# Attention steps ordered batch first: unrolled steps, values product one key tile a step, projection and norms of a batch inside the next batch's steps

## The chip, the cores and the metric

One Trainium2 chip, one of its cores. The metric is the device time of one execution, in microseconds; the profile is of one execution more. Engines are named as in the profile: PE (TensorE), PEld (its weight loads), DVE (VectorE), ACT (ScalarE), POOL (GpSimd), SP (the queue that issues DMAs).

## The reference

A post-norm layer over x of 4 batches (B) by 512 tokens (N) by 128 (D): causal attention with 16 heads (H), whose keys and queries have the full width 128 and whose values have 8 columns each, then a mixture of 8 experts (E) with hidden width 512, of which each token takes the two best.

```python
y = jnp.einsum('bnd,hde->bhne', x, Wkqv) + bkqv[None, :, None, :]
k, q, v = y[..., :128], y[..., 128:256], y[..., 256:]
A = jnp.einsum('bhnd,bhmd->bhnm', q, k) / jnp.sqrt(128)   # causal mask
sa = jnp.einsum('bhnm,bhmd->bnhd', softmax(A), v).reshape(4, 512, 128)
x = _layernorm(x + sa @ Wp + bp)
logits = _ln(xf, router_ln_scale, router_ln_bias) @ router_w.T + router_b
# softmax, two best, renormalised: gates
ys_e = gelu(_ln(xf, scale_e, bias_e) @ w1_e.T + b1_e) @ w2_e.T + b2_e
x = _layernorm(x + sum_e gates[:, e] * ys_e)
```

All is float32. The kernel keeps that accuracy on PE by splitting an operand into a high and a low part in the format f32r and adding three products: `three` does hi*hi, lo*hi and hi*lo. A plain float32 product shows as two records in the profile, an f32r product as one.

## The kernel before

**Set-up.** For each head the product of query and key weights, M_h (129 columns with the key bias), is made on PE and split by ACT and DVE into `m_all`; `x_T` is split into `xt` (hi, lo). Nine jobs (n = 0 to 8) are followed by eight (n = J_V and up, L1124 on) that make the values of two token tiles each, with the 16 columns of the key-side constants, 144 columns: two plain products a tile. Into the eight are woven the first folds: `EARLY_PE`, `EARLY_DVE`.

**Attention steps.** A step g is one head and one batch; batch runs inside head, 64 steps. `attention_steps` emits steps -2 to 5 and the last ones in line and those between in a hardware loop of eight steps per turn, seven turns; with the lags, its back edges lie between step k = 13 and 14, 21 and 22, and so on. In step k, PE issues in this order: the row scores of g = k + 1 (`L1047`, four products of 512, 384, 256 and 128 columns into `ps_rows`, for the row maxima); every fourth step the values product of the head three steps back (`L1059`); every fourth step the four transposes of that product's output (`L1067`); the fold of g = k + 2 (t = M x, three products of 512 columns into `ps_t`); the scores of g = k (`L1034` to `L1036` and `L1095`). The scores are transposed, key tiles in the order 0, 1 with 3, 2, over three banks of `ps_sT` (1280 columns: key tile m meets 4 - m query tiles), and `L1095` adds the shift of each query by ones times `diag`.

The other engines follow one step behind or ahead. ACT: exp in two activations, the first bank (512 columns, `s_exp0`), then the other 768 (`s_exp`); scores(k) wait for the first before the first bank and for the second before the next; then `t_hi` of g = k + 2. DVE: four row maxima of g = k + 1 (`L826`) and `t_lo` of g = k + 2 (`L836`). POOL: the causal mask on the exponentials (`L573`), two small additions and `diag` (`L591`, `L592`).

The values product of a head takes its four batches at once, in four groups of 32 of PE's columns (9 used: 8 values and the row's sum), four key tiles, 16 products of 512 to 128 columns, in plain float32. ACT saves it, four transposes turn it, DVE divides (`L843`, `L846`) into `sa_all`. SP's queue copies M_h, the constants and the values of each head to fixed places (`m_cur`, `s_cur`, `v_cur`) so that the loop can name them.

**Joint.** When all heads are there: per batch, transposes of `sa_all` (A, `L1146`), projection (C, `L1153`), residual and moments on DVE (`L903`, `L888`, `L891`), the power for the router's norm on POOL (R, `L597`), z on DVE (Z, `L896`), its transposes (G, `L1159`) and split. They are written out by hand in tables: `AFTER_*` behind step 67, `UNIT_*` among the units of the first expert.

**Experts.** 128 units (expert, batch, chunk of 128 hidden units), in each the hidden product (three of 512 columns) three units ahead, gelu and hi part on ACT (0.69 and 0.63 us), lo part on DVE, second product. In the first expert's units stand also the router (J, `L1167`), the comparison of logits (DVE, `L922` to `L928`), the choice of experts (K, POOL, `L632` to `L647`), tanh (L, ACT) and gates (L, DVE), their transposes (M, `L1173`). Expert 0 ends with the gates of each batch (Y, POOL); the bias product (`L561`) of the next expert stands in POOL's queue at unit 2.

Of the kernel before, what the change touches and what calls it, by code (L numbers as in the profile page):

```python
# [16 lines left out]
BLK = JT * (JT + 1) // 2  # L33
SC = BLK * P
VS = 32
NP = 8
VC = H * DH + H
# [3 lines left out]

T_AT = {0: 0, 1: 4 * P, 3: 7 * P, 2: 8 * P}

R_AT = {3: (0, 0), 2: (1, 0), 0: (1, 3 * P), 1: (2, 0)}

# [12 lines left out]
class Step:  # L58


    def __init__(self, rounds, r):
        self.rounds, self.r = rounds, r

    def at(self, lag):

        return Step(self.rounds, self.r - lag)

    @property
    def g(self):
        return self.rounds * 8 + self.r  # L70

    @property
    def real(self):
        return not isinstance(self.rounds, int) or 0 <= self.g < G

    @property
    def b(self):
        return self.r % B

    @property  # L80
    def head(self):
        return self.rounds * 2 + self.r // B

    @property
    def half(self):

        return self.rounds + self.r // (2 * B)

    @property
    def parity(self):  # L90
        return (self.r // B) % 2


FIRST_STEP, LOOP_STEP, LAST_STEP = -2, 6, G + 3


def attention_steps(eng, emit, after, first=FIRST_STEP):

    for k in range(first, LOOP_STEP):
        emit(Step(0, k))  # L100
        after(k)
    rounds = G // 8 - 1
    with eng.Fori(0, rounds) as i:
        for r in range(LOOP_STEP, LOOP_STEP + 8):
            emit(Step(i, r))
    for r in range(LOOP_STEP, LAST_STEP - 8 * rounds + 1):
        emit(Step(rounds, r))
        after(8 * rounds + r)
# [8 lines left out]

def post_ln_layer(nc, x, xT_in, wkT_in, wqT_in, wv_in, wp_in, columns, rows, elb, w1, w1T_in, w2T_in, out):
    f32, f32r = mybir.dt.float32, mybir.dt.float32r
    bf16, f16 = mybir.dt.bfloat16, mybir.dt.float16  # L120
# [6 lines left out]
    with ctx:  # L127
# [25 lines left out]
        sa_all = sb("sa_all", [P, NT, D], f32)  # L153

# [9 lines left out]

        saT = sb("saT", [P, 2, N], f32)
# [32 lines left out]

        setup = ExitStack()
        wkT = sb("wkT", [D, H, D + 1], f32, setup)  # L200
        bias_prod = sb("bias_prod", [P, H], f32, setup)
        vc32 = sb("vc32", [P, VC], f32, setup)
        sb("gap", [P, 2 * SC - H * (D + 1) - H - VC], f32, setup)
        wqT = sb("wqT", [D, H, D], f32, setup)
# [1075 lines left out]
```

## Time and profile before

| | us |
|---|---|
| median of 3 runs | 547.63 (544.4 to 549.52) |
| the profiled execution | 549.13, its span 547.4, mean granted clock 0.973 |
| PE busy | 516.4 (94%) |
| DVE busy | 356.2 (65%) |
| ACT busy | 334.6 (61%) |
| POOL busy | 293.4 (54%) |

The span is from the first to the last instruction. A record of PE includes the time in which its columns run through the array, so records overlap, and what a product costs PE is the distance to the start of the next. A granted clock of 1.00 is 2.4 GHz, 0.50 is 1.2 GHz.

### The profile page before, as it was taken

Reading aid. Unit: us, or ns where it says so; the run is one execution under the profiler, and the core shown is the slowest. Engines: PE = TensorE matmul, PEld = TensorE weight load, DVE = VectorE, ACT = ScalarE, POOL = GpSimd, SP = SyncE. Lnnn points to the kernel's source line nnn. Section 1 sums busy time; section 2 is a strip of 40 time slices with the busy share of each in tenths; the row PEclk is TensorE's granted clock in tenths of the full one; section 3 lists DMA queues with packets and bytes.
Section 4 is the critical chain, followed back from the end, with each engine's and each line's share of the span. In section 5 each row is a group of like instructions: output and inputs, shape, how many; then the busy total and the mean of one; then the engine's idle time right before and its main releaser. Section 6 shows DMA issues by size and latency. Waiting matters only on the chain.

```text
span 547.4 us, 10048 instructions
## 1 busy us (share of the span) xinstructions
PE 516.4 (94%) x3044; PEld 427.6 (78%) x3044; DVE 356.2 (65%) x964; ACT 334.6 (61%) x517; POOL 293.4 (54%) x530
## 2 busy tenths in 40 slices
PE   4999999999999999999999966999999999999992
PEld 4988888988898889888988845887787888887781
DVE  5566556555565556555655617886889878778876
ACT  2225545554445544555455432769999999999983
POOL 1446556555655565556555612677793343527734
PEclk9799999999999999999999996989999999999996
DMA  8710000000000000000000001005503304311002
GB/s 284 210 49 2 31 30 1 29 29 29 0 29 29 29 3 26 29 29 13 17 29 19 0 2 57 2 2 119 174 11 124 136 0 134 106 30 77 0 2 77
DMA packets 22840, 27.42 MB, mean 50 GB/s; under 512 B 3712, under 2 KB 16256, under 8 KB 22048
## 3 DMA queue, kind: packets, MB, share of 16 engines
q1 hardware_dynamic: 22528, 26.08, 14.8%
q10 hardware_dynamic: 288, 1.05, 0.6%
q8 instruction: 11, 0.18, 0.1%
q14 instruction: 13, 0.11, 0.1%
HBM read 19.72 MB, written 1.11 MB: 38 GB/s over the span
## 4 chain that ended last, share of the span: by engine, by line
PE 87%; DVE 4%; ACT 2%; issue 2%; POOL 2%; DMA 1%; POOLq 0%; DVEq 0%; SPq 0%; ACTq 0%
PE ps_sT L1036 13%; PE ps_sT L1035 13%; PE ps_sT L1034 13%; PE ps_sT L1095 7%; PE ps_rows L1047 7%; PE bank L1059 7%; PE bank L1034 6%; PE bank L1036 5%; PE bank L1035 5%; PE bank L1067 1%; PE ps_rows L1167 1%; DMA wkT<-in_wkT 1%; DVE h_lo L993 1%; PE ps_rows L1034 1%; PE ps_rows L1036 1%
## 5 line engine op out<-in xcount | busy, mean ns | idle before, releaser
L826 DVE CUSTOM_DVE_ANT_0 saT<-ps_rows,causal_row 128x128 bf16<-128x128 f32 (+3 forms) x256 | 110.4, 488 | 91.2 <-PE ps_rows L1047 76.6
L993 DVE TENSOR_TENSOR h_lo<-h,h_hi 128x512 fp32r<-128x512 f32 x128 | 101.8, 802 | 33.4 <-ACT h_hi L795 32.2
L724 ACT ACTIVATE p<-ps_sT,p_bias 128x512 f32<-128x512 f32 x64 | 44.0, 687 | 113.4 <-PE ps_sT L1095 113.4
L573 POOL TENSOR_SCALAR_AFFINE_SELECT p<-p 128x256 f32<-128x256 f32 x128 | 49.0, 407 | 96.0 <-ACT p L725 96.0
L795 ACT ACTIVATE h_hi<-h 128x512 fp32r<-128x512 f32 x128 | 81.0, 633 | 4.1
L1035 PE MATMUL ps_sT<-t_lo,xt_hi 128*128 128x512 f32 (+3 forms) x256 | 82.4, 322 | 0.0
L1036 PE MATMUL ps_sT<-t_hi,xt_lo 128*128 128x512 f32 (+3 forms) x256 | 82.3, 321 | 0.0
L691 POOL TENSOR_TENSOR acc<-acc,y_g 128x512 f32<-128x512 f32 x27 | 45.1, 1670 | 63.9 <-DVE y_g L1017 63.7
L1034 PE MATMUL ps_sT<-t_hi,xt_hi 128*128 128x512 f32 (+3 forms) x256 | 78.9, 308 | 0.4 <-ACT p L724 0.4
L1095 PE MATMUL ps_sT<-diag,onesr 128*128 128x512 f32 (+1 forms) x192 | 71.9, 374 | 0.0
L591 POOL TENSOR_TENSOR diag<-ident,shift 128x512 fp32r<-128x512 f32 x64 | 66.6, 1040 | 5.0
L836 DVE SCALAR_TENSOR_TENSOR t_lo<-bank,s_cur,t_hi 128x512 fp32r<-128x512 f32 x60 | 44.9, 748 | 28.0 <-ACT t_hi L738 28.0
L725 ACT ACTIVATE p<-ps_sT,p_bias 128x768 f32<-128x768 f32 x64 | 57.1, 892 | 0.0
L1035 PEld LDWEIGHTS ps_sT<-t_lo,xt_hi 128*128 128x128 f32 x256 | 48.1, 188 | 8.6
L1034 PEld LDWEIGHTS ps_sT<-t_hi,xt_hi 128*128 128x128 f32 x256 | 48.3, 189 | 6.3 <-issue 0.8
L1034 PE MATMUL ps_sT<-h_hi,w_hi 128*128 128x512 f32 x128 | 51.1, 400 | 0.5 <-DVE h_lo L993 0.4
L1036 PE MATMUL ps_sT<-h_hi,w_lo 128*128 128x512 f32 x128 | 51.3, 401 | 0.0
L1036 PEld LDWEIGHTS ps_sT<-t_hi,xt_lo 128*128 128x128 f32 x256 | 48.3, 189 | 2.8
L1035 PE MATMUL ps_sT<-h_lo,w_hi 128*128 128x512 f32 x128 | 50.3, 393 | 0.0
L1047 PE MATMUL ps_rows<-xt_hi,t_hi 128*128 128x512 f32 (+3 forms) x256 | 48.1, 309 | 1.3 <-DVE s_all L876 1.3
L792 ACT ACTIVATE h<-bank,b_s 128x512 f32<-128x512 f32 x64 | 43.9, 686 | 7.6 <-PE bank L1036 6.0
L738 ACT ACTIVATE t_hi<-bank,s_cur 128x512 fp32r<-128x512 f32 x60 | 41.4, 690 | 8.0 <-PE bank L1036 8.0
(172 smaller groups left out, 1025.4 us busy)
## 6 DMA issues: line engine op xcount, KB each, us to landing
gate_b<-gates_by_expert SPq DMA_DIRECT2D x6, 1024.0 KB, 4.7
v_cur<-v_all SPq DMA_DIRECT2D x16, 256.0 KB, 2.3
w_raw<-in_w1T SPq DMA_DIRECT2D x8, 256.0 KB, 5.1
w_raw<-in_w2T SPq DMA_DIRECT2D x8, 256.0 KB, 5.6
w_rows<-in_w SPq DMA_DIRECT2D x8, 256.0 KB, 5.9
gate_b<-gates_by_expert SPq DMA_DIRECT2D x8, 256.0 KB, 4.0
m_cur<-m_all SPq DMA_DIRECT2D x15, 128.0 KB, 2.0
wkT<-in_wkT SPq DMA_DIRECT2D x2, 516.0 KB, 7.1
```

The costliest lines, as they stand in the source:

```text
L573: ins = pool.affine_select(out=view, in_=view, compare_op=ALU.is_ge, fill=0.0, base=0, pattern=[[0, 2], [1, P]], channel_multiplier=-1)
L591: pool.tensor_tensor(diag[q][:, 0:JT, :], ident_b, shift[:, q, :].unsqueeze(2).to_broadcast([P, JT, P]), ALU.mult)
L691: pool.tensor_tensor(acc[:, tokens], acc[:, tokens], y_g[:, unit.tile % 2, :], ALU.add).then_inc(s_acc, 1)
L725: act.activation(p32[:, s.r % NP, N:SC], sT[:, N:SC], ACT.Exp, bias=p_bias[:], scale=float(D) ** -0.5).then_inc(s_exp, 1)
L795: act.activation(h_hi[:, v.r % NH, :], h32[:, v.r % NH, :], ACT.Copy).then_inc(s_hhi, 1)
L826: ins = dve.tensor_tensor_reduce(row_scratch[:, bk, at:at + n], ps_rows[:, bk, at:at + n], causal_row[:, N - n:N], 1.0, 2 * MASKED, ALU.ad ...
L993: dve.tensor_tensor(h_lo[:, v.r % NH, :], h32[:, v.r % NH, :], h_hi[:, v.r % NH, :].bitcast(f32), ALU.subtract).then_inc(s_hlo, 1)
L1034: pe.matmul(dst, lhs[0], rhs[0], start=start, stop=False)
L1035: pe.matmul(dst, lhs[0], rhs[1], start=False, stop=False)
L1036: return pe.matmul(dst, lhs[1], rhs[0], start=False, stop=stop)
L1047: ins = pe.matmul(ps_rows[:, bk, at:at + (j + 1) * P], t_s[0][:, s.r % 4, j * P:(j + 1) * P], xt[0][:, s.b * N:s.b * N + (j + 1) * P], sta ...
L1095: ins = pe.matmul(sT[:, T_AT[m]:T_AT[m] + n], onesr[:], tiles[:, m * P:m * P + n], start=False, stop=True)
```

## The change

Batch now runs outside and head inside: `batch_of(g) = g // 16`. The order of heads within a batch (`HEAD_AT`) puts two of them, eight apart, into the same group of 32 columns: the values of one stand in columns 0 to 8 of its 32, of the other in 9 to 17, the rest zero (`v_all` is zeroed whole), and both accumulate into `ps_o`. So eight heads of one batch fill `ps_o`, and the save, the transposes and the division come once for eight steps (O0, O1), not once for four. The values product of four steps (a quad) is cut into four pieces, one key tile m each, at steps 5 + 4n + m: four products, one for each group of columns. The last quad's stand behind the steps (`P`), with the last piece of the one before (`X`).

All 64 steps are written out; the loop, the per-head copies (`m_cur`, `s_cur`, `v_cur`) and their DMAs go. `t_s` has three buffers, not four. exp is one activation over 1280 columns, and scores(k) wait for all of exp(k-1). The row maxima take j = 1 first, whose bank (`spare_bank`, the third of `ps_rows`) then serves, between fold and scores of the same step, the stages of the batch before, at steps 16 b + 13 (O0), 21 (O1), 22 (A), 23 (C), 24 (S, the moments, with R on POOL), 25 (Z), 26 (G). Stages that would fall behind step 63, all of batch 3 but O0, stand in the first expert's units (E saves `ps_o` on DVE, N3 is its O1). The values' set-up products are `three` with split weights `vc`, 144 columns. The arrangement of banks and the tables of the first expert change. The text below is cut: what is left out are declarations, the same bodies under another name, and the removed lines that it replaces.

```diff
-def attention_steps(eng, emit, after, first=FIRST_STEP):
-    for k in range(first, LOOP_STEP):
-        emit(Step(0, k))
-        after(k)
-    rounds = G // 8 - 1
-    with eng.Fori(0, rounds) as i:
-        for r in range(LOOP_STEP, LOOP_STEP + 8):
-            emit(Step(i, r))
...
+MID_AT = {}
+for _b in range(B):
+    for _at, _name in ((13, "O0"), (21, "O1"), (22, "A"), (23, "C"), (24, "S"), (25, "Z"), (26, "G")):
+        if 16 * _b + _at < G:
+            MID_AT.setdefault(16 * _b + _at, []).append((_name, _b))
...
+def piece_at(k):
+    n = (k - 5) // 4
+    return (n, (k - 5) % 4) if k >= 5 and n < G // 4 else None
...
-        AFTER_PE = {67: ["A0", "C0", "A1", "C1", "G0", "A2", "C2", "A3"]}
-        UNIT_PE = {-3: ["C3"], -2: ["G1"], -1: ["J0"], 1: ["J1"], 3: ["G2"], 4: ["J2"], 6: ["G3"],
-                   8: ["J3", "M0"], 11: ["M1"], 14: ["M2"], 17: ["M3"]}
-        UNIT_ACT = {-2: ["G1"], 3: ["G2"], 5: ["L0"], 6: ["G3"], 8: ["L1", "M0"], 11: ["M1", "L2"],
-                    14: ["M2", "L3"], 17: ["M3"]}
+        UNIT_PE = {-2: ["X"], 0: ["P", "N3"], 1: ["A3"], 2: ["J0", "C3"], 3: ["J1"], 4: ["J2"], 5: ["G3"], 7: ["J3"],
+                   8: ["M0"], 11: ["M1"], 12: ["M2"], 16: ["M3"]}
+        UNIT_ACT = {1: ["A3"], 5: ["G3", "L0"], 8: ["L1", "M0"], 9: ["L2"], 11: ["M1"], 12: ["M2"], 13: ["L3"], 16: ["M3"]}
+        UNIT_DVE = {-3: ["E"], -2: ["N3"], 2: ["J0", "C3", "S3"], 3: ["J1"], 4: ["J2", "Z3"], 5: ["G3"], 6: ["L0"], 7: ["J3"],
+                    9: ["L1"], 10: ["L2"], 14: ["L3"]}
+        UNIT_POOL = {2: ["R3", "K0"], 4: ["K1"], 6: ["K2"], 8: ["K3"], 11: ["Y0"],
+                     14: ["Y1"], 15: ["Y2"], 18: ["Y3"], 20: ["F0"], 24: ["F1"]}
...
@@ POOL @@
+            spread_shift(0)
+            for k in range(G):
+                if k >= 1:
+                    mask_probabilities(k - 1)
+                if k + 1 < G:
+                    spread_shift(k + 1)
+                for name, b in MID_AT.get(k, []):
+                    if name == "S":
+                        both_inv_std(b)
+                if k == 56:
+                    first_bias_product(0)
+            mask_probabilities(G - 1)
...
@@ ACT @@
+            def exp(g):
+                act.wait_ge(s_sT, g + 1)
+                if g % 4 == 0:
+                    wait(act, s_pv, g - 4)
+                act.activation(p32[:, g % NP, :], sT, ACT.Exp, bias=p_bias[:], scale=float(D) ** -0.5).then_inc(s_exp, 1)
+            for k in range(G):
+                if k >= 13 and (k - 13) % 8 == 0:
+                    save_half((k - 13) // 8)
+                if k >= 1:
+                    exp(k - 1)
+                if k + 2 < G:
+                    save_t_hi(k + 2)
+                for name, b in MID_AT.get(k, []):
+                    if name == "A":
+                        copy_saT(b, spare_bank)
+                    elif name == "G":
+                        z_hi(b, spare_bank)
...
@@ DVE, set-up job n = J_V + i @@
+                    if i == 1:
+                        save_t_lo(0)
+                    elif i == 3:
+                        save_t_lo(1)
+                    elif i == 4:
+                        row_maxima(0)
...
@@ DVE @@
+            for k in range(G):
+                if k + 1 < G:
+                    row_maxima(k + 1)
+                if k + 2 < G:
+                    save_t_lo(k + 2)
+                for name, b in MID_AT.get(k, []):
+                    mid(k, name, b)
+                for at, job in ((56, w1_hi), (57, w1_lo), (59, w2_lo), (60, hidden_bias)):
+                    if k == at:
+                        job(0, 0, 0)
...
@@ PE @@
+            def values(n, m):
+                b, quad = n // 4, n % 4
+                if m == 0:
+                    pe.wait_ge(s_mask, 4 * n + 4)
...
+                w = (JT - m) * P
+                for a in range(4):
+                    g = 4 * n + a
+                    ins = pe.matmul(ps_o[a * VS:(a + 1) * VS, m * P:N], v_all[:, head_of(g), b * JT + m, :],
+                                    p32[:, g % NP, T_AT[m]:T_AT[m] + w], start=(m == 0 and quad % 2 == 0), stop=(m == JT - 1 and quad % 2 == 1))
+                ins.then_inc(s_pv, 1)
+            def spare_work(k, name, b):
+                if name in ("S", "Z"):
+                    return
+                pe.wait_ge(s_spare, k + 2)
...
+            def spare_bank_free(k):
+                for name, b in MID_AT.get(k - 1, []):
+                    if name in ("O0", "O1"):
+                        pe.wait_ge(s_sa, 2 * b + int(name[1]) + 1)
+                    elif name == "A":
+                        pe.wait_ge(s_saT, b + 1)
+                    elif name == "C":
+                        pe.wait_ge(s_xpre, b + 1)
+                    elif name == "G":
+                        pe.wait_ge(s_zlo, b + 1)
+            def step(k):
+                if k + 1 < G:
+                    spare_bank_free(k)
+                    row_scores(k + 1)
+                if piece_at(k):
+                    values(*piece_at(k))
+                if k + 2 < G:
+                    fold(k + 2)
+                for name, b in MID_AT.get(k, []):
+                    spare_work(k, name, b)
+                scores(k)
...
@@ PE, set-up job n = J_V + i @@
-                        for part in range(2):
-                            ins = pe.matmul(bk[:, a * 256:a * 256 + VC], xt[part][:, t * P:(t + 1) * P].bitcast(f32), vc32[:],
-                                            start=(part == 0), stop=(part == 1))
+                        ins = three(bk[:, a * 256:a * 256 + VC], [w[:, t * P:(t + 1) * P] for w in xt], [w[:] for w in vc])
+                    if i == 1:
+                        pe.wait_ge(s_sact, act_done(J_B))
+                        fold(0)
+                    elif i == 3:
+                        fold(1)
+                        row_scores(0)
```

## Rows read from the trace of the kernel before

**Rows 1.** The busy tenths of PE and ACT in 40 slices of 13.7 us

```profile
PE   4999999999999999999999966999999999999992
ACT  2225545554445544555455432769999999999983
```

**Rows 2.** Stages; length, busy us by engine, granted clock, DMA share, GB/s

```profile
0.00:34.13 34.13, 24.89 (x150) 24.06 (x151) 19.34 (x56) 7.96 (x17) 9.23 (x21) 0.90 0.63 199
34.13:318.90 284.77, 284.34 (x1932) 237.69 (x1930) 160.32 (x597) 141.83 (x204) 161.77 (x378) 1.00 0.06 22
318.90:342.40 23.50, 13.48 (x90) 10.32 (x89) 10.84 (x40) 6.54 (x10) 4.77 (x9) 0.78 0.11 33
342.40:378.80 36.40, 36.06 (x196) 30.05 (x196) 29.04 (x61) 27.54 (x48) 27.52 (x50) 0.95 0.16 31
378.80:535.00 156.20, 155.47 (x674) 124.28 (x673) 128.92 (x180) 146.81 (x230) 84.59 (x64) 1.00 0.22 73
357.90:361.30 3.40, 3.40 (x10) 2.53 (x9) 2.35 (x4) 2.44 (x5) 2.84 (x8) 0.50 0.00 0
```

**Rows 3.** The chain, starts of row scores in some steps; start us, us, what

```profile
84.58 0.59 PE ps_rows L1047 x4
88.38 0.59 PE ps_rows L1047 x4
92.19 0.58 PE ps_rows L1047 x4
...
98.46 0.58 PE ps_rows L1047 x4
...
102.71 0.59 PE ps_rows L1047 x4
```

**Rows 4.** Timeline of PE and its weight loads around one values product

```profile
255.22 0.75 PE L1047 MATMUL ps_rows<-xt_hi,t_hi 128*128 128x512 f32 x4
...
255.90 0.16 PEld L1059 LDWEIGHTS bank<-p,v_cur 128*32 128x32 f32 x8
256.36 0.13 PEld L1059 LDWEIGHTS bank<-p,v_cur 128*32 128x32 f32 x4 [0.30 <-issue]
256.79 0.13 PEld L1059 LDWEIGHTS bank<-p,v_cur 128*32 128x32 f32 x4 [0.30 <-issue]
257.11 0.13 PEld L1059 LDWEIGHTS bank<-p,v_cur 128*32 128x32 f32 x4 [0.19 <-issue]
257.43 0.56 PEld L1059 LDWEIGHTS bank<-p,v_cur 128*32 128x32 f32 x12 [0.19 <-issue]
258.19 0.19 PEld L1034 LDWEIGHTS bank<-xt_hi,m_cur 128*128 128x128 f32 x1 [0.20 <-issue]
```

**Rows 5.** Timeline of PE, last projection and first hidden product

```profile
341.47 1.13 PE L1153 MATMUL ps_sT<-wp_s,saT 128*128 128x128 f32 x8 [0.78 <-ACT saT L748]
342.36 0.47 PE L1034 MATMUL bank<-xt_hi,w_hi 128*128 128x512 f32 x1
```

**Rows 6.** Timeline, exp after the scores, and scores after exp

```profile
247.61 0.75 PE L1047 MATMUL ps_rows<-xt_hi,t_hi 128*128 128x512 f32 x4
247.81 0.69 ACT L724 ACTIVATE p<-ps_sT,p_bias 128x512 f32<-128x512 f32 x1 [1.82 <-PE ps_sT L1095]
...
248.40 0.89 ACT L725 ACTIVATE p<-ps_sT,p_bias 128x768 f32<-128x768 f32 x1
...
315.38 0.69 ACT L724 ACTIVATE p<-ps_sT,p_bias 128x512 f32<-128x512 f32 x1 [1.54 <-PE ps_sT L1095]
...
316.22 0.47 PE L1034 MATMUL ps_sT<-t_hi,xt_hi 128*128 128x512 f32 x1 [0.43 <-ACT p L724]
```

**Rows 7.** One line's instructions; ns min/median/max, first and last start

```profile
L1132 PE MATMUL ps_sT<-vc,xt_hi x24: 286/286/447, 22.7 to 30.9; 128*128 128x144 f32 x24
```

**Rows 8.** POOL's first and last operation of the choice, as rows 7

```profile
L632 POOL TENSOR_TENSOR pair_eq<-pair_eq,order x4: 675/1015/1125, 348.6 to 370.7; 128x256 bf16<-128x256 bf16 x4
L647 POOL TENSOR_TENSOR margin<-logits,half_sum x4: 239/426/657, 355.0 to 376.5; 128x32 f32<-128x32 f32 x4
```

More of the change, by code:

```diff
@@ L55 @@
 R_ALL = R_RB + E
[L58 to L94, printed above, removed]
[L97 to L108 removed]
+LAST_STEP = G - 1
+MID_AT = {}
[3 more added lines that the diff above has]
+            MID_AT.setdefault(16 * _b + _at, []).append((_name, _b))
 def wait(eng, sem, value):
@@ L664, in do @@
                 mid[name[0]](int(name[1]))
-            def after(k):
-                for name in AFTER_POOL.get(k, []):
-                    do(name)
             pool.wait_ge(s_x_in, 16)
@@ L1141, in _, with fold, row_scores @@
-            pe.wait_ge(s_sdve, dve_done(JOBS - 1))
+            def fold(g):
+                wait(pe, s_tlo, g)
+                b, h = batch_of(g), head_of(g)
+                three(ps_t[:], [m_all[:, h, i, :] for i in range(2)], [w[:, b * N:(b + 1) * N] for w in xt]).then_inc(s_t, 1)
+            def row_scores(g):
+                b = batch_of(g)
+                pe.wait_ge(s_thi, g + 1)
+                if g == 0:
+                    pe.wait_ge(s_sdve, dve_done(J_B))
+                wait(pe, s_max, g)
+                for j in reversed(range(JT)):
+                    bk, at = R_AT[j]
+                    ins = pe.matmul(ps_rows[:, bk, at:at + (j + 1) * P], t_s[0][:, g % TB, j * P:(j + 1) * P],
+                                    xt[0][:, b * N:b * N + (j + 1) * P], start=(at == 0), stop=(j != 2))
+                ins.then_inc(s_rows, 1)
@@ new lines, in scores @@
+            def scores(g):
+                b = batch_of(g)
+                pe.wait_ge(s_tlo, g + 1)
+                if g == 0:
+                    pe.wait_ge(s_sdve, dve_done(JOBS - 1))
+                wait(pe, s_exp, g)
+                tiles = diag[g % 2][:].rearrange("p j n -> p (j n)")
+                for key_tiles in ((0,), (1, 3), (2,)):
+                    for m in key_tiles:
+                        n = (JT - m) * P
+                        q0 = m * P
+                        three(sT[:, T_AT[m]:T_AT[m] + n], [w[:, b * N + q0:b * N + q0 + P] for w in xt],
+                              [w[:, g % TB, q0:N] for w in t_s], start=(m == key_tiles[0]), stop=False)
+                    if 0 in key_tiles:
+                        pe.wait_ge(s_diag, g + 1)
+                    m = key_tiles[0]
+                    n = sum(JT - m for m in key_tiles) * P
+                    ins = pe.matmul(sT[:, T_AT[m]:T_AT[m] + n], onesr[:], tiles[:, m * P:m * P + n], start=False, stop=True)
+                ins.then_inc(s_sT, 1)
@@ L1211, in unit_step @@
             def unit_step(unit):
                 work_between(unit, UNIT_PE, LAST_PE, mid)
-                if isinstance(unit.rounds, int) and unit.u == -1:
-                    pe.wait_ge(s_xpre, B)
+                if isinstance(unit.rounds, int) and unit.u == -3:
+                    pe.wait_ge(s_tlo, G)
+                if isinstance(unit.rounds, int) and unit.u == -2:
+                    pe.wait_ge(s_exp, G - 1)
                 v = unit.ahead(W2_LAG)
```

597 lines of the change are left out of this document (277 added, 320 removed).

## The prediction

> **What bounds the kernel now.** I read the slices of the span first [rows 1]: TensorE (PE) stands at 9 from slice 2 to slice 23, drops to 6 in the slice around 330 us, and is full again to the end, while ScalarE (ACT) rises to 9 only in the second half. Then the busy times by stage [rows 2]. Five stages are to be seen: set-up (34.1 us), the attention steps (284.8 us, PE busy 284.3), a joint of 23.5 us in which PE is busy 13.5 us at a mean clock of 0.78, the first expert (36.4 us) and the other seven. So in the steps nothing but PE counts. In the later experts PE and ACT are both nearly full (155.5 and 146.8 of 156.2 us).
>
> What a step costs comes from the chain, by the starts of the four row-score products [rows 3]. 84.58 to 88.38 to 92.19 are plain steps: 3.81 us. 92.19 to 98.46 holds the values product of a head: 6.27 us, so that product costs 2.46. 98.46 to 102.71 holds the four transposes of its output: 4.25, so 0.44. A head is four steps, 18.13 us. The engines beside PE have room: in the 284.8 us DVE is busy 160.3, POOL 161.8 and ACT 141.8 [rows 2]. The step with the loop's back edge at its end (88.38 to 92.19) and the one before it, without, last the same, so I cost unrolling itself at nothing. The Trainium skill (Runtime: NRT & Kernel Launch, Instruction fetch mechanics) says that a taken branch to code outside the fetched window stalls the fetch; by it six back edges would be saved; this trace shows no such stall, and the sum takes none.
>
> **The values product, four pieces in place of one block.** The arithmetic stays: 59 pieces in the steps, one (X) and one full block (P) behind them. But a piece is a change of shape on PE, from 128 columns of weights to four groups of 32 and back. The loads of the block show the price [rows 4]: they start in fours at 255.90, 256.36, 256.79, 257.11, 257.43, that is one pass of 512 columns each 0.43, of 384 each 0.32; two passes per key tile (128 products appear as 512 records). With 256 and 128 columns in proportion the passes sum to 2.16 us. The block costs 2.46, so 0.30 is lost once per block: about 0.09 before it (255.22 to 255.90 is 0.68, against 0.59 from row scores to fold in a plain step), the rest behind it, as the fold's weights are loaded only at 258.19, 0.11 after the last pass could give way, and its second product is late by 0.06, with 0.03 at the first pass. A loss that sits at entry and exit doesn't depend on length, so pieces cost 1.16, 0.94, 0.74 and 0.52 for key tiles 0 to 3: 3.36 per round in place of 2.46. Fourteen full rounds and three pieces are 49.9 us against 15 blocks at 36.9: **+13.0**. Bounds: 0 if a changeover hides, +13 as read; below nothing is excluded, since the passes remain.
> The Trainium skill (TensorEngine Tiling (Array Packing), Key Properties) says that changing the tiling mode, not merely the tile, drains TensorE. By that, the trace agrees with its 0.30 us, each piece pays, and the term is the +13.0; were it not so, 0.
>
> **Output transposes, once per eight heads-of-a-batch.** 15 lots of 0.44 before scores(63) become 7 at 0.42 to 0.44: **-3.4**.
>
> **Projection and z of batches 0 to 2, now inside steps.** Per batch: A four transposes at 0.42 as above, C the projection 0.89 (341.47 to 342.36, full clock [rows 5]), G 0.42; three batches: **+5.3**. I looked for waits. spare_work waits for the first of the four maxima: DVE starts it 1.03 us into a step and needs 0.42, while PE reaches the place at 0.59 + 0.74 + piece, past 1.8. The bank is needed back at the next row scores, 4.9 to 5.4 us into these steps; its readers stand in ACT and DVE behind t_hi and t_lo, end by about 4.8, and queue no PE work beyond that. On POOL the S stage waits for moments behind spread_shift and delays the next mask by some 0.5 us, with 1.9 us of slack at the diag wait. I cost these at nothing; they'd cost up to 0.5 each on 17 places.
>
> **One exp of 1280 columns.** Now scores(k) waits for the first 512 only. ACT begins 0.20 us after row scores start (247.61, 247.81) and takes 0.69, and 0.89 for 768: 0.80 ns a column, so 1.30 for 1280 [rows 6]. ACT's end to PE's start costs 0.15 (315.38 + 0.69 to 316.22). So scores(k) may start at 1.65. PE gets there at 1.33 without a piece: steps 1 to 4 stall 0.32 each, **+1.3**. With the shortest piece it is there at 1.84: hidden, by 0.19. Without row scores and fold behind them, steps 62 and 63 lose about **+0.5** more than before.
> Sum for the steps: +13.0 - 3.4 + 5.3 + 1.3 + 0.5 = **+16.7**.
>
> **Set-up.** The values of a tile take four records, 0.49 us a tile, 64 records in all [rows 7]; three f32r products of 144 columns cost about 0.34, as the 128-column f32r products in the scores start 0.11 apart. DVE's pair of adds per job becomes three, plus a split of the weights (0.5 us, ahead of need). But t_lo(1) no longer stands behind row_maxima(0), and fold(1) and row_scores(0) come earlier. Following the queues, row_maxima(0) ends at 29 instead of 30.66, the diag at 31.1 and scores(0) starts near 31.0 instead of 34.13: **-3.1** (bounds -1 and -4, as PE idles 1.7 us there and its clock was 0.5 from 16.6 to 23.4).
>
> **The joint.** scores(63) now start at 316.22 - 3.1 + 16.7 = 329.8 and last 2.48: 332.3. The 23.5 us go: the first hidden product follows at once, at 332.3 instead of 342.36, **-10.0**, as batches 0 to 2 have their z. Its waits (s_tlo, s_exp of step 62) are past.
>
> **The first expert** takes over batch 3. PE has more to do: X 0.52, P 2.46, about 0.95 of waiting for the copy of ps_o (DVE 0.6 and two handovers), N3 and A3 0.42 each, C3 0.89, less G1 and G2: +4.8; the 3.4 us at half clock (357.9 to 361.3 [rows 2]), worth 1.6, may not recur. That alone would be +2 to +5. But POOL's choice of experts is a chain too: from 348.6, 6.2 us after the first hidden product, to 376.5 + 0.66, four batches [rows 8], some 6.3 us each, one bias product (1.26) among them; it already sits on the chain in front of ScalarE's tanh at 377.2. In the new order K0 stands behind R3, R3 behind S3, S3 behind C3, which PE reaches only after P, N3, h and y of two units, A3 and J0, at +12.3 us. Moments (0.69 + 0.87 + 0.38) end at +14.7, the power at +16.2, so K0 runs +16.3 to +22.7, K1 to +30.1 (bias product ahead of it), K2 to +36.3, K3 to +42.6, against +34.8 now. The tanh L1 and L2 stand in ACT's queue ahead of units 11 and 12, at units 8 and 9. ACT is free for L2 at about +32.3 and waits until +36.3; the gelus behind it and the gates (M2 on PE) wait too. PE starts unit 16 at +44.8 by these queues. Now it does at 378.8, +36.4. **+8.4**; bounds +2.2 (chain hidden) and +10.
> The end (last unit, norms, stores) keeps its order: nothing.
>
> **Sum** on the profiled run: -10.0 + 8.4 = -1.6 on a span of 547.4. That run took 549.13 in all, 1.7 beyond its span, and 1.5 above the median of 547.63; I carry the difference over: **546.0**.
>
> **Rivals.**
> (1) The pieces' changeovers hide, as the queue has the fold behind them: 13.0 less, 533. For it: only blocks of 16 were seen. Against: entry and exit are both visible and the loads at 258.19 came late.
> (2) The choice of experts doesn't hold up ACT: first expert +2.2, 539.8. For: POOL's small operations took 0.2 us where DVE was quiet, and up to 0.7 where not. Against: K3 was on the chain before, and starts later now.
> (3) Slower: the short pieces are paced by their loads. A 32-column load lasts 0.106 us; if the eight of a piece ran one by one, 0.85 us, key tile 3 would cost 0.63 more and key tile 2 0.42: over 15 rounds +15.8, 562. It decides from the point where a pass (0.11 us) is shorter than four loads. Against: in the block the last pass pair kept its time with loads 7 ns apart in a group of four (0.13 us for four).
> (4) The moved work doesn't hide: a stage waits 0.3 to 0.5 us for its bank at 17 places, +5 to +8: 551 to 554.
>
> **How the numbers follow.** This kernel's measurement tells a change from none at about 1%, 5.5 us: faster is under 542.2, slower over 553.1. Forecast 0.50 (own range 541 to 551), rival 1 0.14, rival 2 0.21, rival 3 0.07, rival 4 0.08. Faster: rival 1, most of rival 2 and the forecast's low edge, 0.35. Slower: rival 3 and a part of 4, 0.09. Range: to the middle of rival 1 and the low part of rival 4, 534 to 552.
>
> **What the new profile would show.** Starts of row scores 4.97, 4.75, 4.55 and 4.33 us apart for key tiles 0 to 3 (rival 1: 0.30 less each; rival 3: the last two longer); plain first steps of 4.13; steps 22, 23 and 26 longer by 0.42, 0.89, 0.42 and no more; first hidden product near 332; no PE gap over 1 us between steps and experts but the one for o_s; a wait of ACT on POOL's margin of 1 and of 4 us in the first expert, its unit 16 at 377. The forecast is wrong above all if the changeover or those two waits have another size.

## The result, and the profile after

The changed kernel takes 552.95 us in the median of 20 runs (549.36 to 556.71), the kernel before, on the same chip, 548.68 us (544.40 to 553.11). The ratio is 1.0079, with a 95% interval from 1.0050 to 1.0107. I had forecast 546.0 us, range 534 to 552: the time lies 1 us outside, and on the other side of no change.

The profiled execution of the changed kernel took 549.99 us (span 548.1, mean granted clock 0.982), that of before 549.13 (span 547.4, clock 0.973). These two differ by 0.9 us and the medians by 4.3. A number of this case can't be read without knowing why: executions of one kernel fall in groups about 3 us apart, each with a clock of its own. The 20 of the changed kernel are nine at 549.4 to 550.4 (clock 0.980 to 0.985), six at 552.8 to 553.5 (0.973 to 0.977) and five at 556.0 to 556.7 (0.968). The profiled one is of the lowest group. Below, two kernels are compared by their lowest groups.

I read the slices first: busy tenths of PE and ACT and tenths of the granted clock, in 40 slices.

```profile
PE   4999999999999999999999998799999999999992
ACT  2234444444344444444453447259999999999983
PEclk9799999999999999999999999989999999999996
```

The dip of PE that stood at slice 24 [rows 1] is gone; a smaller one (8, then 7) stands at slices 25 and 26, with an 8 of the clock behind it. The same stages as in [rows 2], cut at the first scores, the first hidden product, unit 16 and the last hidden products (columns as there):

```profile
0.00:30.53 30.53, 22.02 (x134) 20.86 (x134) 22.65 (x65) 7.98 (x17) 9.25 (x20) 0.89 0.67 217
30.53:332.06 301.53, 299.75 (x1940) 236.84 (x1940) 174.48 (x634) 133.40 (x139) 167.01 (x387) 1.00 0.01 4
332.06:378.35 46.29, 39.85 (x243) 31.57 (x241) 28.24 (x58) 28.45 (x48) 25.54 (x51) 0.96 0.08 25
378.35:534.60 156.25, 154.91 (x672) 124.44 (x672) 128.69 (x180) 147.09 (x230) 84.28 (x64) 1.00 0.22 73
534.60:548.10 13.50, 3.27 (x14) 1.71 (x12) 8.51 (x34) 4.65 (x12) 6.23 (x11) 0.64 0.25 78
```

Set-up is 3.6 us shorter, the steps are 16.8 longer (301.53 against 284.77), the joint of 23.5 is gone, and the first expert has 46.3 us for 36.4 (9.9 more). The last two rows can't be compared with [rows 2] as they stand, since they are cut at different places. The first product of the last unit starts at 534.85 us before and at 535.19 now:

```profile
534.85 0.50 PE L1034 MATMUL ps_sT<-h_hi,w_hi 128*128 128x512 f32 x1
```
```profile
535.19 0.50 PE L997 MATMUL ps_sT<-h_hi,w_hi 128*128 128x512 f32 x1
```

Cut there, the seven other experts take 156.84 us for 156.05 (0.8 more) and the end 12.95 for 12.56 (0.4 more). The 0.8 is a wait for gates at the start of the stretch: PE waits 1.07 us for those of batch 3, where it waited 0.23 before. Sum of all stages: +0.7. One stretch stands out: the first expert, 46.29 us with PE busy 39.85. The chain shows the steps, by the starts of row scores (start us, us, what):

```profile
50.20 0.58 PE ps_rows L1015 x4
50.78 1.00 PE ps_o L1053 x8
55.17 0.58 PE ps_rows L1015 x4
55.75 0.78 PE ps_o L1053 x8
59.92 0.58 PE ps_rows L1015 x4
60.50 0.57 PE ps_o L1053 x8
64.47 0.58 PE ps_rows L1015 x4
65.04 0.36 PE ps_o L1053 x8
68.79 0.58 PE ps_rows L1015 x4
```

Steps with the piece of key tile 0 to 3 last 4.97, 4.75, 4.55 and 4.32 us, where [rows 3] had 6.27, 4.25 and twice 3.81: a round of four takes 18.59 for 18.13. The steps with A, C and G are 0.44, 0.90 and 0.44 longer than their neighbours, and no other instruction of PE waits in the steps, but for the exponential.

In the first expert, the timelines of PE, DVE and POOL (start us, us, engine, line, operation, and in brackets the idle time before and what ended it), one fence for each engine's rows:

```profile
357.63 1.08 PE L1079 MATMUL ps_rows<-ident,z 128*128 128x128 f32 x4 [5.37 <-DVE z L821]
```
```profile
353.51 0.19 DVE L854 TENSOR_TENSOR logits<-ps_o,rbias 128x32 f32<-128x32 f32 x1 [2.34 <-POOL margin L545]
353.74 1.17 DVE L859 TENSOR_TENSOR pair_gt<-logits 128x256 bf16<-128x256 f32 x1
354.83 0.88 DVE L860 TENSOR_TENSOR pair_eq<-logits 128x256 bf16<-128x256 f32 x1
355.64 1.85 DVE L821 TENSOR_SCALAR z<-x_pre,mv,rstd_z 128x128 f32<-128x128 f32 x4
```
```profile
347.49 1.01 POOL L495 TENSOR_TENSOR rstd_z<-var_eps,neg_half 128x4 f32<-128x4 f32 x1
348.46 0.70 POOL L530 TENSOR_TENSOR pair_eq<-pair_eq,order 128x256 bf16<-128x256 bf16 x1
...
353.17 0.24 POOL L545 TENSOR_TENSOR margin<-logits,half_sum 128x32 f32<-128x32 f32 x1
```

Read it from PE back. PE stands 5.37 us ahead of the transposes of z of batch 3. All that z needs of POOL, rstd_z, is there at 348.50. But in DVE's order z stands behind the comparison of batch 2 (J2), and J2 writes the buffers of batch 0 and so waits until POOL has ended its choice of batch 0 (K0, 348.46 to 353.41). DVE is idle 2.34 us, then compares, then makes z; both are slow here, as the third experiment shows. The clock is at half from 357.4 to 360.8 behind PE's gap. Before, K0 started at the same 348.6 [rows 8], but 6.2 us into the first expert and not 16.4.

### The profile page after: what moved, and what is told of

The parts are those of the page before. It is cut to its first block, busy times and chain, and to the rows that moved or that the text cites. A ratio compares the mean times of both kernels' runs of the same rounds, so it can differ in the third digit from the quotient of the medians.

```text
span 548.1 us, 9075 instructions
## 1 busy us (share of the span) xinstructions
PE 519.8 (95%) x2996; PEld 415.4 (76%) x2996; DVE 362.6 (66%) x968; ACT 321.6 (59%) x444; POOL 292.3 (53%) x530
## 3 DMA queue, kind: packets, MB, share of 16 engines
q10 hardware_dynamic: 288, 1.05, 0.5%
## 4 chain that ended last, share of the span: by engine, by line
PE 85%; DVE 5%; ACT 3%; POOL 2%; issue 2%; DMA 1%; POOLq 0%; DVEq 0%; SPq 0%; ACTq 0%
PE ps_sT L999 13%; PE ps_sT L998 13%; PE ps_sT L997 13%; PE ps_o L1053 8%; PE ps_sT L1038 7%; PE ps_rows L1015 6%; PE ps_t L997 6%; PE ps_t L998 4%; PE ps_t L999 4%; PE ps_rows L997 2%; PE ps_rows L998 2%; PE ps_rows L999 2%; ACT p L630 1%; DMA wkT<-in_wkT 1%; DVE h_lo L956 1%
## 5 line engine op out<-in xcount | busy, mean ns | idle before, releaser
L742 DVE CUSTOM_DVE_ANT_0 row_scratch<-ps_rows,causal_row 128x256 bf16<-128x256 f32 (+3 forms) x256 | 110.3, 487 | 88.7 <-PE ps_rows L1015 88.6
L630 ACT ACTIVATE p<-ps_sT,p_bias 128x1280 f32<-128x1280 f32 x64 | 85.0, 1329 | 120.6 <-PE ps_sT L1038 120.6
L997 PE MATMUL ps_sT<-t_hi,xt_hi 128*128 128x512 f32 (+3 forms) x256 | 80.7, 315 | 1.8 <-ACT p L630 1.6
L624 ACT ACTIVATE t_hi<-ps_t,t_bias 128x512 fp32r<-128x512 f32 x64 | 44.2, 691 | 58.2 <-PE ps_t L999 58.1
L733 DVE SCALAR_TENSOR_TENSOR t_lo<-ps_t,t_bias,t_hi 128x512 fp32r<-128x512 f32 x64 | 48.0, 750 | 33.6 <-ACT t_hi L624 33.6
L704 ACT ACTIVATE h<-ps_rows,b_s 128x512 f32<-128x512 f32 x64 | 43.8, 684 | 8.9 <-PE ps_rows L999 7.7
L1053 PE MATMUL ps_o<-p,v_all 128*32 128x128 f32 (+3 forms) x512 | 47.1, 444 | 0.0
```

The source lines that it names most:

```text
L630: act.activation(p32[:, g % NP, :], sT, ACT.Exp, bias=p_bias[:], scale=float(D) ** -0.5).then_inc(s_exp, 1)
L742: ins = dve.tensor_tensor_reduce(row_scratch[:, bk, at:at + n], ps_rows[:, bk, at:at + n], causal_row[:, N - n:N], 1.0, 2 * MASKED, ALU.ad ...
L997: pe.matmul(dst, lhs[0], rhs[0], start=start, stop=False)
L1053: ins = pe.matmul(ps_o[a * VS:(a + 1) * VS, m * P:N], v_all[:, head_of(g), b * JT + m, :], p32[:, g % NP, T_AT[m]:T_AT[m] + w], start=(m = ...
```

## The experiments

Edits are shown shortened. The table has the median, the mean of the lowest group with its runs of all, and the ratio to the kernel before with its 95% interval:

```
kernel                                   median   lowest group    ratio, interval
changed, again                           550.08   549.7, 7 of 12  1.0069 [1.0036, 1.0103]
z ahead of J2                            551.54   547.0, 5 of 12  1.0036 [0.9998, 1.0074]
third buffer for J2                      548.43   547.8, 7 of 12  1.0024 [0.9993, 1.0056]
K0 ahead of rstd_z                       546.81   546.2, 7 of 12  1.0004 [0.9963, 1.0046]
two exponentials                         550.25   547.2, 5 of 12  1.0019 [0.9993, 1.0045]
two exponentials, values block           537.05   536.8, 4 of 6   0.9844 [0.9803, 0.9885]
 + z ahead, third buffer                 536.87   535.7, 3 of 6   0.9769 [0.9745, 0.9792]
 + K0 ahead, tanh ahead, third buffer    538.50   534.7, 2 of 6   0.9836 [0.9772, 0.9900]
before, values product in three pieces   555.56   554.9, 3 of 6   1.0166 [1.0132, 1.0200]
```

The runs come from three chips: lines 1, 2, 6 and 9 of the table from one, lines 3, 5 and 7 from a second, lines 4 and 8 from a third, on which the kernel before had medians of 547.76, 547.63 and 549.09. The intervals of lines 2 to 5 overlap that of line 1, so none of these four is told from the changed kernel by its ratio alone. Their readings rest on the lowest groups and, more firmly, on one stretch of the traces: from the transposes of o_s to those of the last gates (PE, in the first expert), which no length of set-up touches. It takes 41.6 and 42.5 us in the two traces of the changed kernel.

**The changed kernel again.** No edit.

> The changed kernel once more, to see where its runs differ. Its 20 runs fall into three heaps, near 550, 553 and 556 us, with mean clocks of 0.98, 0.975 and 0.968. Theory A: the wait of 5.4 us of PE in the first expert (for z of batch 3) lets the granted clock fall for a stretch behind it, longer in some runs than in others; then a run of another heap shows more time at half clock between 345 and 375 us and the same steps. Theory B: the clock falls somewhere in the steps or in the set-up; then the difference stands there. Ratio to the kernel before 1.005 to 1.011 by both.

Measured 550.08 in the median, the same three groups (549.3 to 550.2, 552.6 to 552.9, 556.2), 7, 3 and 2 of 12. The result stands; how many runs fall in which group moves the median by 3 us. Theory A fails: this profiled run is of the lowest group though its half clock behind the wait lasts 6.8 us, twice as long as in the first profile (3.4).

**z of batch 3 ahead of the comparison.**

```
-  UNIT_DVE 4: ["J2", "Z3"]
+  UNIT_DVE 4: ["Z3", "J2"]
```

> The changed kernel with one swap in DVE's table: at unit 4 of the first expert z of batch 3 (Z3) ahead of the comparison of batch 2's logits (J2), which waits for POOL's margin of batch 0. Theory A: PE's wait of 5.4 us for z goes, the tanh of batch 0 isn't held up behind z's copy on ACT, so POOL's third choice starts 2.9 us earlier, and the quiet runs get 3 us shorter (547); the heaps at 553 and 556 go too, so the median falls by 5 or more, below that of the kernel before (ratio about 0.995). Rival: POOL's chain of choices sets the end of this stage anyway and the wait only moves to the tanh; then under 1 us, and the heaps stay.

The lowest group went down by 2.7 us, near theory A's 3, but the groups above it stayed (7 of the 12 runs), so that the median did not fall at all and the ratio is not the 0.995 that I expected. In the profiled execution, one of the highest group (554.82), PE no longer waits for z; it waits for what is next late, the low part of batch 3's transposed z (xt_lo), which stands behind J2 on DVE, and for gates (waits of PE: engine, tile, line, releaser; us in total, times, longest):

```profile
PE ps_o L1087 <- DVE xt_lo L842: 2.5, 1, 2.5
PE ps_o L1093 <- DVE gates L865: 0.9, 1, 0.9
```

So 5.4 us of wait became 2.5, as J2 still holds DVE for 1.42 us until POOL's margin. The stretch takes 40.2 us.

**Take away what J2 waits for.** Three buffers in place of two:

```
-  pair_gt, pair_eq, logits: [P, 2, ...], index b % 2;  wait(dve, s_margin, b - 1)
+  pair_gt, pair_eq, logits: [P, 3, ...], index b % 3;  wait(dve, s_margin, b - 2)
```

> The changed kernel, with three buffers in place of two for the logits and the two comparison tiles, so that the comparison of batch 2 no longer waits for GpSimd to end the choice of batch 0. Theory (that wait, with z of batch 3 queued behind it on VectorE, is what PE's 5.4 us in the first expert come from): the comparison starts at about 351.2, z at 352.7 to 354.5, the wait of PE shrinks from 5.4 to 2 us or less and the half clock behind it goes or shrinks; the tanh of batch 0 and with it the choice of batch 2 follow earlier by 3 us; 2.5 to 5 us less, a median of 545.5 to 547.5 beside 550.1, ratio 0.996 to 1.0. Rival (GpSimd's four choices, which start at 348.5 and end at 376.3, set the end of the first expert whatever z does): PE's wait moves to the gates of batches 0 to 3, and at most 1 us is won.

```profile
PE ps_rows L1093 <- DVE gates L865: 1.7, 1, 1.7
PE ps_rows L1079 <- DVE z L821: 1.1, 1, 1.1
```

The wait fell from 5.4 to 1.1 us, and the clock stayed at its full level from 24.8 to 536.7 us: the wait was J2's. It had two parts. J2 starts at 351.04 in place of 353.51, which is 2.5 us. And from J2's start to the end of z it is 2.1 us in place of 4.0:

```profile
351.25 0.43 DVE L859 TENSOR_TENSOR pair_gt<-logits 128x256 bf16<-128x256 f32 x1
351.61 0.42 DVE L860 TENSOR_TENSOR pair_eq<-logits 128x256 bf16<-128x256 f32 x1
```

In the changed kernel the same two took 1.17 and 0.88 us, beside POOL's bias product (128x512) and the first of K1, and z 1.85 us for 1.20. Together the two parts are the 4.3 us by which the wait fell.

The stretch takes 38.2 us, 3.4 less than in the first trace of the changed kernel. That is not all of what went, since the gates, which PE had found ready behind its gap or waited 1.3 us for, are now late by 1.7, 1.1 and 0.7 us. The lowest group lies only 1.9 us lower, less than the 2.5 to 5 that I expected (its seven runs are again two lots, four at 547.1 to 547.5 and three at 548.3 to 548.6). A part of the missing time stands in the trace: from the start of the last normalisation (DVE x_out) to the end of the span it is 5.2 us, and 4.4 in the changed kernel. The three versions with a third buffer all have 5.2 to 5.3 there, all others of the changed kernel 4.4, the kernel before 4.0. The cause is open. Of both theories a part holds: the wait was J2's, and POOL's row of four choices takes some of it back.

**The choice ahead of the inverse deviation on POOL**, two buffers as before.

```
-  UNIT_POOL 2: ["R3", "K0"]
+  UNIT_POOL 2: ["K0", "R3"]
```

> The changed kernel with two entries of GpSimd's order turned round: the choice of batch 0 ahead of the inverse deviation of batch 3, with two buffers as before. In the changed kernel the comparison of batch 0 is done at 344.6, and GpSimd waits until 346.7 for the moments of batch 3, then starts the choice at 348.5. Theory (it is the wait for this choice that holds VectorE and z, and GpSimd's four choices that come due next): the choice runs from 344.6 to 349.5, the comparison of batch 2 starts at about 351.2 without a wait, z ends at about 353.4, PE's wait shrinks from 5.4 to 1.5 us without a third buffer, the half clock behind it goes, and the gates of batches 0 to 3 come up to 4 us sooner, so that more is won than the 2.5 us of the third buffer (lowest runs 547.1 beside 549.6): 4.5 to 7 us, lowest runs 542.5 to 545. Rival (the wait moves to the inverse deviation, now 2.9 us later): lowest runs near 547, like those of the third buffer. Second rival (something else than GpSimd holds the gates): between the two.

K0 ran from 344.06 to 349.06, J2 without a wait at 350.50, and the lowest group lies 3.5 us under that of the changed kernel, between the theory (4.5 to 7) and the third buffer's 1.9. But these groups are of different chips, and in the traces the order is the other way round: the stretch takes 39.3 us, 2.3 less than in the changed kernel, where the third buffer took 3.4 off. PE's wait for z shrank to 3.2 us, not 1.5, and the half clock behind it stayed (356.3 to 359.7). DVE took 1.50 us for the second half of the comparison and 2.28 for the four instructions of z, where the third buffer's run took 0.42 and 1.20:

```profile
351.06 1.50 DVE L860 TENSOR_TENSOR pair_eq<-logits 128x256 bf16<-128x256 f32 x1
352.49 2.28 DVE L821 TENSOR_SCALAR z<-x_pre,mv,rstd_z 128x128 f32<-128x128 f32 x4
```
```profile
351.96 1.20 DVE L821 TENSOR_SCALAR z<-x_pre,mv,rstd_z 128x128 f32<-128x128 f32 x4
```

Beside the last of these, POOL was in its small operations of 0.2 to 0.5 us; beside the other two it was in the bias product and the wide ones of K1:

```profile
350.79 1.50 POOL L460 TENSOR_TENSOR w_lb<-w_rows,lb_b 128x512 f32<-128x512 f32 x1
352.24 0.85 POOL L530 TENSOR_TENSOR pair_eq<-pair_eq,order 128x256 bf16<-128x256 bf16 x1
353.17 0.67 POOL L532 TENSOR_TENSOR pair_gt<-pair_gt,pair_eq 128x256 bf16<-128x256 bf16 x1
```

**Two exponentials in the changed kernel.**

```
-  activation(p32[g], sT, Exp).then_inc(s_exp)
+  activation(p32[g, 0:N], sT[0:N], Exp).then_inc(s_exp0)
+  activation(p32[g, N:], sT[N:], Exp).then_inc(s_exp)       # PE waits for each ahead of its bank
```

> The changed kernel, with the exponential written as two instructions again, one for each bank of the scores. The exponential of one instruction takes 1.34 us and shows as a stall of 0.3 us in each of steps 1 to 4 and nowhere else that the trace shows. Theory (the exponential is hidden in all steps that have a piece of the values product): 1.2 us are won in those four steps and some tenths ahead of the first hidden product, 1.5 to 2.4 us in all, a median of about 548 beside 550.1 of the changed kernel, a ratio to the kernel before near 1.002; ScalarE is busier by some 12 us in the steps and nobody waits for it. Rival (the two instructions of ScalarE cost in the steps what they save ahead of them): no difference, ratio near 1.006.

The lowest group fell by 2.5 us. Steps 1 to 4 take 3.81 to 3.84 us where the changed kernel takes 4.24 each, 0.42 apiece, and PE's wait ahead of scores(63) is 0.30 in place of 0.94. All later intervals of the row scores are the same to 0.01 or 0.02 us. The theory holds, with a little more in each step than it gave; the median (550.25) hides it, as seven of the 12 runs fell in higher groups.

**The values product as one block again**, in the first of the four steps (so the piece X behind the steps goes), with two exponentials; all else as changed.

```
-  if piece_at(k): values(*piece_at(k))
+  if piece_at(k) and piece_at(k)[1] == 0:
+      for m in range(JT): values(piece_at(k)[0], m)
```

> The changed kernel with the values product of a quad as one block again (at step 4n + 5, its four key tiles in a row, no piece X behind the steps), and with exp in two activations as before, so that plain steps don't wait for exp. Theory A (a changeover costs 0.30 us for each piece): four steps take 17.7 us in place of 18.6, 13 us in all, and 2 us more from the exp stalls of the first and last steps: 15 us less than the changed kernel, ratio to the kernel before about 0.98. Rival (the steps lengthened for another reason, such as fetching unrolled code or weights read from v_all): the four steps stay near 18.6, and at most the 2 us come.

```profile
58.40 0.58 PE ps_rows L1017 x4
...
62.22 0.58 PE ps_rows L1017 x4
...
66.06 0.58 PE ps_rows L1017 x4
66.64 2.29 PE ps_o L1057 x32
...
72.32 0.59 PE ps_rows L1017 x4
```

The plain steps are back at 3.82 and 3.84, the step with the block takes 6.26. A round is 17.75 us for 18.59: 0.84 for three changeovers, 0.28 each. From the second row scores to the first hidden product it is 289.7 us (28.80 to 318.45) for 303.0 (29.04 to 332.06), 13.4 less: 12.2 by blocks in the steps, 2.5 by the exponential, and 1.3 goes back in two waits at the steps' end (0.9 on the exponential, 0.4 on POOL's mask of p). The lowest group is 12.9 us lower, 15 were expected. The two repairs together make the kernel 1.6% faster than before (1.2 to 2.0%).

**The kernel before, with its block in three pieces** (key tile 0, key tile 1, key tiles 2 and 3), in three steps one after the other; two more changeovers per block. The last head keeps its block.

```
-  at lag 3: for m in range(JT): products
+  for lag, tiles in ((3, (0,)), (4, (1,)), (5, (2, 3))): products of these tiles
```

> The kernel before, loop and all, with the values product of heads 0 to 14 in three pieces (key tile 0, key tile 1, key tiles 2 and 3) in three successive steps; save, transposes and division come two steps later. Theory A: two changeovers more for each of 15 heads, 0.60 us, so +9.0 us, ratio 1.016. Rival (a changeover is hidden unless the step has other work): 0 to 2 us, ratio 1.00.

```profile
91.64 0.58 PE ps_rows L1062 x4
...
96.61 0.58 PE ps_rows L1062 x4
...
101.36 0.58 PE ps_rows L1062 x4
...
106.10 0.58 PE ps_rows L1062 x4
```

Steps of 4.97, 4.75 and 4.74: the pieces cost 1.16, 0.94 and 0.93 over a plain 3.81, together 3.03 where the block costs 2.46 [rows 3], 0.57 for two changeovers. The ratio of 1.0166 is 9.1 us, where 9.0 was expected. So the price belongs to the pieces and not to the new loop order. Both experiments price a further piece; whether it is the change of shape on PE, the change from f32r to plain float32 or weights that are loaded later, they don't tell apart.

**All repairs together**, with z first and three buffers:

> All the repairs together: the values product as one block per head in the first of the four steps, two exponentials, z of batch 3 ahead of the comparison of batch 2, and three buffers for logits and comparison tiles. Theory (the gains add, as they lie in different stretches): 537.05 of the blocks with two exponentials, less 3 to 5 us in the first expert, 532 to 534, ratio 0.972 to 0.976. Rival (GpSimd's choices set the end of the first expert): 536 to 537, ratio 0.980.

Lowest group 535.7: 1.1 us under the block version, not 3 to 5. PE doesn't wait for z at all, but for gates, once 1.7 us and twice, 3.2 us together; the rival was right about the cause: POOL's choices set the end of this stretch. The stretch is 38.5 us, for 42.7 in the block version's trace, and 0.9 goes at the end of the span, as with the third buffer alone.

```profile
PE ps_o L1097 <- DVE gates L867: 3.2, 2, 2.5
PE ps_rows L1097 <- DVE gates L867: 1.7, 1, 1.7
```

**The same with K0 ahead of rstd_z** on POOL, the tanh of batch 0 ahead of G3 on ACT, and z behind J2 again:

> The values product as one block, two exponentials, three buffers for logits and comparison tiles, the choice of batch 0 ahead of the inverse deviation of batch 3 on GpSimd, and the tanh of batch 0 ahead of the transposed z of batch 3 on ScalarE (z behind the comparison of batch 2 again, as in the changed kernel). Beside the version that had z first, whose PE waited 4.9 us for gates: theory (GpSimd's choices set those waits) the choices come 3.9 us sooner and 3 to 4 us are won, lowest runs 531 to 532.5, ratio to the kernel before 0.969 to 0.973. Rival (the inverse deviation, later now, takes it back): lowest runs 534 to 536, ratio 0.976.

Lowest group 534.7, of two runs: in the rival's 534 to 536, but not by its mechanism. The inverse deviation is there at 341.30, and z starts only at 342.97, behind a second half of the comparison that takes 1.50 us; z itself takes 2.29. So what takes the gain back is again DVE beside POOL's wide instructions. The gates cost PE 1.5 us and z 3.2. The first expert trades one late thing for another: PE waits 6.7 us in all for z, xt_lo or gates in the changed kernel, 3.4 with z first, and 4.4 to 4.9 in the other four orders. Both last versions beat the two kernels; with six runs each, spread over the groups, I can't say which is better.

**The kernel before again.**

> The kernel before, once more with a profile. Its times lie in several heaps 2 to 3 us apart (543, 545, 547.5, 549.3), each at a clock of its own. Theory (the heaps differ in how many microseconds of half clock fall into the set-up and the stretch between the steps and the first expert, not in the program): the steps from their first to their last row scores take the same 284.7 us within 0.1 us, and the difference of the span is all in the other stretches, where the half clock lies in other places than in the first profile. Rival (the heaps come from loads or from queues): the clock rows are the same and an engine waits longer for a transfer.

Its run took 550.02 us, span 548.3, clock 0.973: the same group as the first profile, so it can't tell the groups apart. From the second row scores to the last shown, both take the same time: 33.22 to 310.23 here, 277.01, and 32.69 to 309.79 before, 277.10. The half clock lay elsewhere, 321.3 to 324.7 in place of 327.2 to 330.6, and the block of values products behind the steps took 3.78 us in place of 2.41. Inconclusive on the groups.

**What the groups are in the changed kernel** can be read from three traces of it and its variants, which have the same set-up. No trace of the changed kernel itself is of its second or third group, so that these are its groups is inferred. The stretch of half clock in the set-up (columns as in [rows 2]): the changed kernel, the one with two exponentials, the one with z first:

```profile
19.46:26.27 6.81, 6.81 (x27) 6.14 (x26) 4.50 (x15) 1.38 (x2) 3.37 (x3) 0.50 0.38 107
```
```profile
16.75:30.39 13.64, 13.64 (x58) 12.96 (x58) 7.56 (x22) 2.08 (x4) 5.85 (x4) 0.50 0.42 124
```
```profile
17.29:37.76 20.47, 20.47 (x81) 19.07 (x81) 12.94 (x48) 2.77 (x5) 8.25 (x11) 0.50 0.25 75
```

6.8, 13.6 and 20.5 us at 1.2 GHz with PE busy throughout. Ahead of the first, PE was at 2.4 GHz and without a gap from 12.6 us on, but from 13.92 to 17.41 it was in 32 products of a single column. The row scores ahead of the first scores start at 29.04, 32.45 and 33.76, and the first hidden product, where z first changes nothing yet, at 332.06 and 338.31 (longest stretch): 6.25 us for 13.7 more of half clock. That is the 3.1 to 3.3 us between neighbouring groups of the changed kernel, twice; with z first the groups lie 4.6 and 3.2 us apart, which this alone doesn't give. In the kernel before this stretch was 6.8 us in both traces, and 3.4 in its version with three pieces. What decides its length in a given execution, and what the groups of the kernel before are (542.5 to 545.2, 546.4 to 548.3, 548.9 to 550.5, and four runs at 552.6 to 553.1), I could not settle.

## Why the prediction was wrong

**Right, to a tenth or two.** The changeover: 4.97, 4.75, 4.55 and 4.33 forecast, 4.97, 4.75, 4.55 and 4.32 found, and two experiments priced it from both sides (0.28 and 0.285 each). The steps in all: +16.7 forecast, +16.8 found. A, C and G: 5.3 forecast, three times 0.44 + 0.90 + 0.44, 5.3. First hidden product: 332.3, found at 332.06. K0 at +16.3, found at +16.4. That the choice of experts delays the gates was right too: K3 ended at +44.2 (forecast +42.6).

**Small misses that cancel.** The exponential stalls a step by 0.42, not 0.32, and scores(63) by 0.94: some 0.8 us more. Set-up gained 3.6 and not 3.1.

**Wrong: "no PE gap over 1 us between steps and experts but the one for o_s".** This is the step that failed in the mechanism. I followed K0 from POOL forward, to tanh, gates and ACT's queue, and not backward to the engine that fills its input. The wait of the comparison of batch b on the margin of batch b - 2, with two buffers, costs nothing while K0 runs early. The change puts K0 10 us later into the stretch, past the point where J2 and z want the buffers, and z is queued behind J2 on DVE. That is 5.4 us of PE and a return to half clock: some 2.5 us are the late start of J2, 1.9 are J2 and z made slow beside POOL's wide instructions, which the sum of the prediction did not have, and 1.1 remain when J2 doesn't wait. It is 1.5 us in the stage's sum (9.9 for 8.4) and not more, since the waits that I had forecast there (1 and 4 us of ACT on the margins) shrank in its shadow to 1.1 and 0.9: an engine that is late already doesn't wait for the next one. What a repair gives is 3.4 us of the stretch with the third buffer and 2.3 with K0 first.

**Wrong: the end and the other experts cost nothing.** Cut at the same instruction, the seven experts take 0.8 us more, the wait for the last gates, and the end 0.4. The last transposes and the last normalisation both start 0.34 and 0.35 us later than before; the 0.4 lies behind them (4.4 us for 4.0 to the end of the span, the same in every trace of either kernel), and I have no cause for it.

**Wrong: one execution carried over to the median.** This is the larger part. The forecast is 7.0 us under the measured median. By the traces the mechanics missed by 2.3 us of span (+0.7 for -1.6), and 0.1 lies outside the span. Of the rest, 1.05 us is the base: I took the median of three runs, 547.63, and that of 20 is 548.68. And 3.4 us is that the two profiled executions lie differently among their kernels' runs, that of before 0.45 above its median, that of the changed kernel 3.0 below. I took for granted that the half clock of the set-up keeps its length. In the changed kernel and its variants it was 6.8 us in five traces of nine, and 10.2, 13.6, 20.5 and 20.5 in the others, and the changed kernel's median run is of the second group. That the longer half clock goes with the denser set-up of the changed kernel is a guess: the traces show it only there, and no run tested it.

**Luck.** Two small terms of the sum are off against their own rows: 15 lots of 0.44 less 7 are 3.5, not 3.4, and three times 0.42 + 0.89 + 0.42 is 5.2, not 5.3. They cancel.

**The rivals.** None of the four came true. The short pieces are not paced by their loads (rival 3: key tile 3 cost 0.51 and not 1.15), the changeovers don't hide (rival 1), the moved A, C and G do (rival 4), and the choice chain does hold (rival 2). The median falls into the 551 to 554 of rival 4, but not for its reason: the trace has no such wait for a bank in the steps. The wait for a buffer came in the first expert.

## What to carry to other kernels

When a step is moved to a later place, ask not only who waits for its result but who waits to refill its inputs, and what is queued behind that writer: a double buffer that was free by habit becomes the critical wait. A product in another tile shape should, by this case, be cut as rarely as the dependencies allow; here each cut cost 0.28 us, and one block for each four steps in the same loop order, with two exponentials, turned 0.8% slower into 1.6% faster. And where executions fall in groups, forecast from the lowest group of several runs, not from the one that was profiled, and compare versions by a stretch of their traces as well. A stage is compared only between cuts at the same instruction.

## What the runs showed of the hardware

With PE busy throughout, it stayed at 1.2 GHz for 6.8, 13.6 and 20.5 us at the same place of the set-up in three versions that share it, and each 6.8 us more cost some 3.1 us (first hidden product at 332.06 and 338.31).

VectorE's instructions lasted up to 3.6 times as long beside wide ones of GpSimd: z took 0.57 us an instruction (2.28 for four) beside K1 and 0.30 (1.20 for four) beside small ones, the first half of the comparison 1.17 against 0.43, and the second half 0.88 and, with the choice ahead, 1.50 against 0.42. The Trainium skill (SBUF — State Buffer, SBUF: two separate sides) says that VectorE and GpSimd share one pair of ports under an exclusive lock, and that a VectorE instruction with two inputs from SBUF (against a GpSimd instruction that reads SBUF), or in a mode that uses two ports, blocks while GpSimd holds it. By that, the trace agrees: the instructions of VectorE that last longer are those beside wide ones of GpSimd, and the two comparisons read logits from SBUF twice. Which of the two conditions z meets, no run shows.
